# Local attention: odd probabilities normalised from PSUM, k normalisation and norm bounds on GpSimd, new step lists

**Profile.** One profiled execution on the slowest core, in us unless ns is written; L12 is line 12 of the kernel. 1 busy time (PEld: TensorE's weight loads), 2 busy tenths in 40 slices (PEclk: granted clock), 3 DMA queues, 4 the chain that ended last, 5 costly groups with the idle time before them and its releaser, 6 DMA issues. The chain is left out here.

```text
span 417.0 us, 9605 instructions; the slowest of 8 cores (407.3 to 417.0 us)
## 1 busy us (share of the span) xinstructions
PE 351.4 (84%) x3128; PEld 270.8 (65%) x3128; DVE 281.3 (67%) x746; ACT 291.1 (70%) x812; POOL 230.9 (55%) x298
## 2 busy tenths in 40 slices
PE   5377999999999999888659778989889888987745
PEld 5265666777777777565446657867767767766635
DVE  1544587666666666735388988898989889785231
ACT  1357687887888788853167758878879888877631
POOL 1173345374565544452787868585775788581210
PEclk9577799999999999989899989999999999998896
DMA  6784000000000320000212010111110101111010
GB/s 132 192 239 110 0 2 2 2 2 2 1 2 2 134 51 2 1 2 1 65 28 62 13 31 11 40 39 28 40 39 14 40 21 33 39 40 27 14 25 14
DMA packets 24361, 16.06 MB, mean 39 GB/s; under 512 B 13612, under 2 KB 21624, under 8 KB 24312
## 3 DMA queue, kind: packets, MB, share of 16 engines
q1 hardware_dynamic: 24136, 15.38, 15.0%
q10 hardware_dynamic: 176, 0.07, 0.1%
HBM read 9.13 MB, written 0.55 MB: 23 GB/s over the span
## 5 line engine op out<-in xcount | busy, mean ns | idle before, releaser
L331 POOL TENSOR_SCALAR f_causal_L<-f_causal_L,rinv 128x128 f32<-128x128 f32 (+3 forms) x128 | 65.3, 533 | 70.5 <-DVE rinv L543 70.5
L405 ACT ACTIVATE f_causal_L<-f_causal_L,nmax 128x256 f32<-128x256 f32 (+3 forms) x128 | 71.2, 560 | 22.8 <-DVE nmax L529 22.7
L529 DVE CUSTOM_DVE_ANT_0 f_causal_L<-bank,f_rows 128x256 f32<-128x256 f32 (+3 forms) x128 | 58.4, 479 | 22.4 <-PE bank L650 19.4
L1172 ACT ACTIVATE f_L<-bank,f_nmax,f_rn 128x128 f32<-128x128 f32 x128 | 56.9, 464 | 8.7 <-DVE f_nmax L1361 8.6
L1058 POOL TENSOR_TENSOR f_rn<-f_ssq,f_mhalf 128x16 f32<-128x16 f32 x16 | 46.6, 2915 | 20.4 <-DVE f_ssq L1337 10.1
L1038 POOL TENSOR_TENSOR f_causal_L<-f_rows 128x256 f32<-128x256 f32 x64 | 51.6, 827 | 3.5 <-DVE f_rows L1286 3.5
L672 PE MATMUL bank<-ident,f_causal_L 128*128 128x128 f32 x320 | 47.6, 282 | 3.7 <-DVE PT L232 3.4
L672 PEld LDWEIGHTS bank<-ident,f_causal_L 128*128 128x128 f32 x320 | 38.1, 145 | 14.3 <-issue 5.9
L694 PE MATMUL bank<-PT,v 128*64 128x512 f32 (+3 forms) x256 | 38.0, 439 | 0.4 <-DVE f_acc L565 0.4
L232 ACT ACTIVATE PT<-bank 128x512 f32<-128x512 f32 x48 | 28.4, 591 | 5.6 <-PE bank L672 5.4
L650 PE MATMUL bank<-k_hi,q_hi 64*128 64x128 f32 (+3 forms) x128 | 24.4, 370 | 6.8 <-DVE k_lo L496 4.7
(11 more groups left out here) (166 smaller groups left out, 955.0 us busy)
## 6 DMA issues: line engine op xcount, KB each, us to landing
f_causal_L<-f_causal_L SPq DMA_DIRECT2D x28, 128.0 KB, 2.3
f_rows<-bias_rows SPq DMA_DIRECT2D x4, 512.0 KB, 9.0
f_w_raw<-in_L_ffn_wqkv SPq DMA_DIRECT2D x1, 768.0 KB, 5.7
f_rows<-in_L_ffn_wqkv SPq DMA_DIRECT2D x1, 768.0 KB, 5.5
f_w<-in_L_ffn_w SPq DMA_DIRECT2D x2, 341.0 KB
f_acc<-in_L_attn_x SPq DMA_DIRECT2D x2, 256.0 KB, 7.2
f_causal_L<-in_L_attn_Wq SPq DMA_DIRECT2D x1, 512.0 KB, 9.3
f_causal_L<-in_L_attn_Wk SPq DMA_DIRECT2D x1, 512.0 KB, 7.6
```

Of the source, the lines that this page charges most:

```text
L331: nc.gpsimd.tensor_scalar(t, t, rinv[:, h % RING, a, i:i + 1], 1.0, ALU.mult, ALU.mult).then_inc(s_N, 1)
L405: nc.scalar.activation(t, t, ACT.Exp, bias=nmax[:, ep % RING, a, i:i + 1], scale=-1.0, accum_out=rsum[:, ep % RING, a, i:i + 1]).then_inc( ...
L529: nc.vector.tensor_tensor_reduce(out=L[:, p % RING, a, LOFF[i]:LOFF[i] + (i + 1) * P], in0=ps_s[a][i], in1=bias_tab[:, 2 * p + a, T - (i + ...
L1172: nc.scalar.activation(L[:, r, a, k, :], ps_s[a][:, k * P:k * P + P], ACT.Exp, bias=nmax[:, r, a, k:k + 1], scale=rn[:, r, 2 * k + a:2 * k ...
```

**Starting point.**

| | us |
|---|---|
| median of 3 runs | 417.65 (414.42 to 417.8) |
| span of the profiled execution, slowest core | 417.0 |
| spans of the other cores | 407.3 to 413.9 |
| busy: PE, DVE, ACT, POOL | 351.4, 281.3, 291.1, 230.9 |

**Computes.**

```python
xn = layernorm(x)                                   # x: (16, 512, 128), f32
x = x + causal_attn(xn) + ffn_ref(xn)               # causal_attn: 16 heads of 64, with a position bias

def _layer(x, ...):                                 # ffn_ref: two of these, 8 heads of 64
    h = shift_token(x)
    q, k, v = split_heads(h @ wqkv)                 # 128 -> 3 * 512
    q = l2norm(q) * qs; k = l2norm(k) * ksc
    q, k = rotary_xpos(q, k)
    o = local_attention(q, k, v)                    # window 64, looks one window back, softmax
    x = x + o @ wo
    h = layernorm(shift_token(x)) * lg + lb
    a, g = split(h @ w1 + b1)                       # 128 -> 2 * 341
    return x + (a * gelu(g)) @ w2 + b2

l2norm(t) = t / clip(norm(t), 1e-12)
```

**Change tried.**

- The exponentials of the odd heads are written back over the scores in PSUM, and VectorE multiplies them from there with the reciprocal sums into `L`. The next tile's scores wait for that multiplication (`probs_odd`) where they waited for the exponentials; the exponentials of the odd heads no longer wait for the transposes of an earlier tile, the multiplication does.
- `normalise_k` (k times its inverse norms, 128x512) and the clip of the sums of squares (128x16) go from VectorE to GpSimd; the clip becomes the first part of `norms`, and the squares wait for the sums, not for the clip.
- The lists of steps of SyncE, GpSimd, ScalarE, VectorE and TensorE are rewritten. Some steps of GpSimd's preparation of weights move to other slots. SyncE's list (shifted loads, window rows of v, stores) is left out below.

```diff
--- before.py
+++ after.py
@@ -496,7 +496,7 @@
                 nc.vector.tensor_tensor(tiles_of(lo[:, h % 2, :]), src, tiles_of(hi[:, h % 2, :].bitcast(F32)),
                                         ALU.subtract).then_inc(s_low, 1)
 
-            _, (input_low, rotary_products_q, rotary_products_k, sum_q, sum_k, clip, normalise_k) = transformer_vector(nc, dve, c, w)
+            _, (input_low, rotary_products_q, rotary_products_k, sum_q, sum_k) = transformer_vector(nc, dve, c, w)
             nc.vector.memset(ext[:, P + NREL:EXT], NEG).then_inc(s_ext, 2)
             dve.wait_ge(s_rel, 16)
             nc.vector.tensor_copy(ext[:, 0:P], ext[:, P:P + 1].to_broadcast([H, P])).then_inc(s_ext, 1)
@@ -578,7 +578,6 @@
 
                     sum_q(0)
                     sum_k(0)
-                    clip(0)
                     rotary_products_q(0)
                     rotary_products_k(0)
             pair_slots(dve, slot, 4)
@@ -1051,11 +1050,23 @@
     @steps
     def norms(g):
 
-        pool.wait_ge(att["ssq"], g + 1)
+        pool.wait_ge(att["ssum"], 2 * (g + 1))
+        pool.wait_ge(att["rn"], max(g - 1, 0))
+        nc.gpsimd.tensor_scalar(ssq[:, g % 2, :], w["ssum"][:], 1.0e-24, None, ALU.max).then_inc(att["ssq"], 1)
         for a in ("exp_even", "exp_odd"):
             pool.wait_ge(att[a], max(FC * (g - 1), 0))
         pool.wait_ge(att["kr"], max(g - 1, 0))
+        pool.wait_ge(att["ssq"], g + 1)
         nc.gpsimd.tensor_tensor(rn[:, g % 2, :], ssq[:, g % 2, :], w["mhalf"][:], ALU.pow).then_inc(att["rn"], 1)
+
+    @steps
+    def normalise_k(g):
+
+        pool.wait_ge(att["rn"], g + 1)
+        pool.wait_ge(att["k_rotated"], 2 * (g + 1))
+        kr = qkr[:, g % 2, 1].rearrange("p (h e) -> p h e", h=FH)
+        nc.gpsimd.tensor_tensor(kr, kr, rn[:, g % 2, FH:2 * FH].unsqueeze(2).to_broadcast([P, FH, DH]),
+                                ALU.mult).then_inc(att["kr"], 1)
 
     @steps
     def probs_even(g):
@@ -1090,27 +1101,35 @@
 
     def run():
         for s in range(SLOTS):
-            rotate_q(tile(s - 9, 0))
+            norms(tile(s - 9, 0))
+            if s == 14:
+                prepare_mlp(nc, pool, w, 1, 1)
+            rotate_k(tile(s - 9, 0))
+            scale(pair(s - 11))
+            normalise_k(tile(s - 9, 0))
+            probs_even(tile(s - 10, 1))
+            if s == 11:
+                prepare_mlp(nc, pool, w, 0, 1)
+            if s == 2:
+                prepare_attention(nc, pool, w, 1, 0)
+            rotate_q(tile(s - 9, 1))
+            norms(tile(s - 9, 1))
             if s == 12:
-                prepare_mlp(nc, pool, w, 1, 0)
+                prepare_attention(nc, pool, w, 1, 3)
+            rotate_k(tile(s - 9, 1))
+            low(pair(s - 11))
             if s == 10:
                 prepare_mlp(nc, pool, w, 0, 0)
-            join(pair(s - 11))
-            probs_even(tile(s - 10, 0))
-            if s == 15:
-                prepare_mlp(nc, pool, w, 1, 1)
-            norms(tile(s - 9, 0))
-            scale(pair(s - 11))
-            rotate_k(tile(s - 9, 0))
-            probs_even(tile(s - 10, 1))
-            if s == 10:
-                prepare_mlp(nc, pool, w, 0, 1)
-            rotate_q(tile(s - 9, 1))
-            low(pair(s - 11))
-            rotate_k(tile(s - 9, 1))
-            norms(tile(s - 9, 1))
-            if 2 <= s < 6:
-                prepare_attention(nc, pool, w, 1, s - 2)
+            normalise_k(tile(s - 9, 1))
+            rotate_q(tile(s - 8, 0))
+            probs_even(tile(s - 9, 0))
+            if s == 13:
+                prepare_mlp(nc, pool, w, 1, 0)
+            if s == 4:
+                prepare_attention(nc, pool, w, 1, 1)
+            join(pair(s - 10))
+            if s == 11:
+                prepare_attention(nc, pool, w, 1, 2)
     return run, (rotate_q, rotate_k, norms)
 
 
@@ -1131,7 +1150,7 @@
 
     def square(g, k):
         act.wait_ge(att[("q_done", "k_done")[k]], g + 1)
-        act.wait_ge(att["ssq"], max(g - 1, 0))
+        act.wait_ge(att["ssum"], max(2 * (g - 1), 0))
         nc.scalar.activation(sq[:, g % 2, k, :], (ps_q, ps_k)[k][:], ACT.Square).then_inc(
             att[("q_squared", "k_squared")[k]], 1)
 
@@ -1167,9 +1186,11 @@
 
         r = g % 2
         act.wait_ge(att["nmax"], g + 1)
-        act.wait_ge(att["PT_done"], max(2 * (g - 1), 0))
+        if a == 0:
+            act.wait_ge(att["PT_done"], max(2 * (g - 1), 0))
         for k in range(FC):
-            nc.scalar.activation(L[:, r, a, k, :], ps_s[a][:, k * P:k * P + P], ACT.Exp,
+            scores = ps_s[a][:, k * P:k * P + P]
+            nc.scalar.activation(L[:, r, 0, k, :] if a == 0 else scores, scores, ACT.Exp,
                                  bias=nmax[:, r, a, k:k + 1], scale=rn[:, r, 2 * k + a:2 * k + a + 1],
                                  accum_out=rsum[:, r, a, k:k + 1]).then_inc(att[("exp_even", "exp_odd")[a]], 1)
 
@@ -1232,30 +1253,30 @@
 
     def run():
         for s in range(SLOTS):
+            square_k(tile(s - 3, 0))
+            q_T_out(tile(s - 4, 1))
+            k_T_out(tile(s - 4, 1))
+            gelu(pair(s - 6), 0)
+            input_high(tile(s - 3, 1))
+            gelu(pair(s - 6), 1)
+            probs_out_even(tile(s - 4, 0))
+            square_q(tile(s - 3, 1))
             probs_out_odd(tile(s - 4, 0))
             gelu(pair(s - 6), 2)
             exps_even(tile(s - 4, 1))
+            exps_odd(tile(s - 4, 1))
             q_T_out(tile(s - 3, 0))
-            exps_odd(tile(s - 4, 1))
+            square_k(tile(s - 3, 1))
             k_T_out(tile(s - 3, 0))
-            square_k(tile(s - 3, 1))
+            weighed_out(tile(s - 4, 0))
+            input_high(tile(s - 2, 0))
+            probs_out_even(tile(s - 4, 1))
             affine(pair(s - 5))
-            input_high(tile(s - 2, 0))
-            weighed_out(tile(s - 4, 0))
-            probs_out_even(tile(s - 4, 1))
             probs_out_odd(tile(s - 4, 1))
             square_q(tile(s - 2, 0))
             exps_even(tile(s - 3, 0))
             exps_odd(tile(s - 3, 0))
             weighed_out(tile(s - 4, 1))
-            q_T_out(tile(s - 3, 1))
-            k_T_out(tile(s - 3, 1))
-            square_k(tile(s - 2, 0))
-            gelu(pair(s - 5), 0)
-            input_high(tile(s - 2, 1))
-            gelu(pair(s - 5), 1)
-            probs_out_even(tile(s - 3, 0))
-            square_q(tile(s - 2, 1))
     return run, (input_high, square_q, square_k)
 
 
@@ -1328,22 +1349,6 @@
     def sum_k(g):
 
         sums(g, 1)
-
-    @steps
-    def clip(g):
-
-        dve.wait_ge(att["ssum"], 2 * (g + 1))
-        dve.wait_ge(att["rn"], max(g - 1, 0))
-        nc.vector.tensor_scalar(ssq[:, g % 2, :], w["ssum"][:], 1.0e-24, None, ALU.max).then_inc(att["ssq"], 1)
-
-    @steps
-    def normalise_k(g):
-
-        dve.wait_ge(att["rn"], g + 1)
-        dve.wait_ge(att["k_rotated"], 2 * (g + 1))
-        kr = qkr[:, g % 2, 1].rearrange("p (h e) -> p h e", h=FH)
-        nc.vector.tensor_tensor(kr, kr, rn[:, g % 2, FH:2 * FH].unsqueeze(2).to_broadcast([P, FH, DH]),
-                                ALU.mult).then_inc(att["kr"], 1)
 
     @steps
     def maxima(g):
@@ -1376,8 +1381,8 @@
 
         inverse(g, 1)
         dve.wait_ge(att["rinv_odd"], g + 1)
-        a = L[:, g % 2, 1]
-        nc.vector.tensor_tensor(a, a, rinv[:, g % 2, 1].unsqueeze(2).to_broadcast([P, FC, P]),
+        dve.wait_ge(att["PT_done"], max(2 * (g - 1), 0))
+        nc.vector.tensor_tensor(L[:, g % 2, 1], ps_s[1][:].rearrange("p (k j) -> p k j", k=FC), rinv[:, g % 2, 1].unsqueeze(2).to_broadcast([P, FC, P]),
                                 ALU.mult).then_inc(att["probs_odd"], 1)
 
     @steps
@@ -1442,37 +1447,33 @@
 
     def run():
         for s in range(SLOTS):
-            maxima(tile(s - 2, 1))
+            sum_q(tile(s - 1, 1))
             gated(pair(s - 4), 2)
             statistics(pair(s - 3))
-            sum_q(tile(s - 1, 1))
+            values_out(tile(s - 1, 0))
             mlp_add(pair(s - 4))
             mlp_normalise(pair(s - 3))
-            values_out(tile(s - 1, 0))
             inverse_even(tile(s - 2, 1))
-            normalise_k(tile(s - 1, 0))
             rotary_products_q(tile(s - 1, 1))
             probs_odd(tile(s - 2, 1))
+            sum_k(tile(s - 1, 1))
             rotary_products_k(tile(s - 1, 1))
             input_low(tile(s, 0))
-            sum_k(tile(s - 1, 1))
-            clip(tile(s - 1, 1))
             maxima(tile(s - 1, 0))
+            add(tile(s - 2, 0))
+            values_out(tile(s - 1, 1))
             rotary_products_q(tile(s, 0))
-            add(tile(s - 2, 0))
-            normalise_k(tile(s - 1, 1))
-            values_out(tile(s - 1, 1))
+            sum_q(tile(s, 0))
             inverse_even(tile(s - 1, 0))
-            sum_q(tile(s, 0))
             probs_odd(tile(s - 1, 0))
+            sum_k(tile(s, 0))
             add(tile(s - 2, 1))
-            sum_k(tile(s, 0))
-            clip(tile(s, 0))
```

(31 more changed lines are left out.)

**Outcome.** Faster: a run takes 3.7% less time than it did.

| | before | after |
|---|---|---|
| median, us | 416.66 (4 runs) | 401.03 (4 runs, 399.43 to 402.77) |
| ratio | | 0.9625, 95% interval 0.958 to 0.9669 |
| span of the profiled execution, slowest core | 417.0 | 399.9 |

The change made the kernel 15.6 us faster.

The account below looks back on a forecast made before the run. VectorE's relief of 1.8 us per tile would leave TensorE's 10.0 us as the limit; half of its 1.4 us idle time, 0.7 us over some fourteen tiles, gives 10 us: likeliest 408 us, range 398 to 418.

Parts of the forecast that it names:

- VectorE's load: Transformer layers, per tile: VectorE, busy 10.5 us, would lose 1.8 us and fall to about 8.7 us.
- The three savings in instruction time: On VectorE per tile: k normalisation 0.94 us, clip 0.44, odd probabilities read from PSUM 0.45 (1.13 to 0.68).
- GpSimd's load: Per tile: GpSimd's 8.1 us plus a 128x512 multiply at 1.22 and a small clip at 0.3, about 9.6 us.
- The step that failed: TensorE idles 1.4 us per tile; about half, 0.7 us, comes back over some fourteen steady tiles, 10 us.
- TensorE's limit: Transformer layers: the limit passes from VectorE to TensorE's 10.0 us per tile, GpSimd and ScalarE close behind.
- The strongest way to the other side: GpSimd's power, clip and k normalisation set the period: 0.4 us more per tile, about 424 us; slower by over 1%: 0.15.
- The ends: Beginning ramp and end are latency chains and gain little; GpSimd's slower k normalisation behind its long power costs a bit.

**Why the prediction had the direction and too small a size.**

**What was forecast.** That VectorE, the fullest engine of the transformer layers (27.48 of 30 us busy), would lose 1.8 us per tile of 128 tokens; that TensorE at 10.0 us would then be the limit; and that about half of TensorE's 1.4 us of idle time per tile would come back, 0.7 us in 14 tiles, 10 us in all, for 408 us. The kernel went from 416.66 to 401.03 us.

**The main cause, as measured.** The time per tile fell from 11.32 to 10.19 us on the median core, over 15 steps 17 us, and the end gave 2 us back. Two things had to come together for it: less work on VectorE, and lists of steps on all engines that were ordered for that division of work. With the new division of work and the old lists the kernel took 414.3 us (11.11 us per tile), with the new lists and the old division 415.0 us (11.20). Singly they save 0.20 and 0.12 us per tile, together 1.13.

**VectorE's load: nearly held.** Its busy time was forecast to fall by 1.8 us, from 10.5 to 8.7 us per tile, and fell by 1.5, from 10.1 to 8.6. The three savings in instruction time were as forecast; instructions that follow one another directly overlap a little, so their sum is more than the busy time that goes with them. The odd probabilities read from PSUM took 0.692 us against 1.128 from SBUF; forecast was 0.68, taken from the rotary products, which have the same shape and source.

**GpSimd's load: too high.** Forecast were 9.6 us per tile, from 8.1 and a multiply at 1.22 and a clip at 0.3; measured were 8.9. The added operations took 1.04 and 0.25 us, and the old ones became shorter too: the rotations went from 0.842 to 0.731 us each (four per tile, so 0.44 us), the even probabilities from 1.220 to 1.041. The price was read from a kernel in which the two engines slowed each other.

**The step that failed: what of the idle time comes back, and by what.** That half of TensorE's 1.4 us of idle time would come back was an assumption with no row behind it, and it was made for the moved work alone; the rewritten lists got no term at all. By the moved work alone the pace gains 0.20 us per tile, not 0.7. Over twelve whole tiles TensorE's idle time per tile went from 1.54 us (9.93 busy of 11.47) to 0.69 (9.68 of 10.37), so 0.85 came back, a little over half. That the share came out so near is luck, as most of it needed the lists.

**TensorE's limit: somewhat too high.** The 10.0 us came from one stretch of 30 us, which holds no whole number of tiles, and the clock was taken as full. Over twelve tiles TensorE was busy 9.93 us per tile before, with a granted clock of 0.98 to 0.99 there, and 9.68 after, with 0.99 to 1.00. These 0.25 us, for which the forecast had no term, go with the clock: with the old lists and the new division of work, too, it was 9.67 to 9.70 us on the cores with 1.00, and 9.83 on those with 0.97. Together with the 0.85 us they are the 1.10 by which these tiles became shorter. The step was also taken 15 times and not 14, which is 1 us more.

**Why the relief alone does so little.** With the old lists and the new division of work no engine was busy over 9.7 us of a tile of 11.1, and VectorE had only 8.6. VectorE came early to the addition of the output projection and stood there, 9.2 us in 120, since the projection comes where it did before; and TensorE's weight loads stood 6.2 us waiting for the normalised k. I read this so: an engine that is relieved arrives earlier at its next fixed meeting with another engine, and the gain is had only where the meeting is moved too. With all the new lists the same two waits were 5.2 and 0.9 us. Exchanging the lists on two engines only shows how tight this is: with VectorE's and GpSimd's new and the others' old, 430.72 us, slower than before. With the other three new and these two old it took 415.16 us.

**Which part of the work counted.** With the new lists and clip and k normalisation back on VectorE the kernel took 409.4 us, that is 8 us more; with the odd probabilities back in SBUF it took 402.18 us, 1 us more, which is within what the intervals leave open. Useless sums of 1.34 us per tile added to VectorE, with GpSimd's work left as it was, gave 404.61 us. So half of the loss of pace with clip and k normalisation put back (0.28 of 0.57 us per tile) can be had from VectorE's time alone. That the other half goes with where these steps stand and what they wait for is argued and not shown. The place does count: the same k normalisation two or three steps later in VectorE's list took the kernel to 421.62 us, with TensorE waiting for it in every tile and a granted clock of 0.92 to 0.95 in place of 0.99 to 1.00, which by estimate is the larger part of the 12 us.

**The strongest way to the other side** was that GpSimd, with power, clip and k normalisation in one row, would set the pace and the kernel take 424 us. It did not: GpSimd is busy 8.9 of 10.3 us (9.2 of 10.4 over twelve tiles), and TensorE's weight loads waited for the normalised k 0.9 us in 120.

**The ends: the sign was right.** The forecast expected the beginning and the end to gain little, and perhaps to cost a bit through GpSimd's later k normalisation. The end cost 2 us, by another way: the last tile's exponentials start 3.65 us behind their bounds, before 1.6, as ScalarE's list has other steps ahead of them; the median tail grew from 32.4 to 34.4 us.

**Open.** Which of the moved steps in the lists matter most was not found: no smaller set than all lists was shown to work. Nor was a list made for the old division of work with equal care, so the 415.0 us of the new lists with the old division is one arrangement, not the best; and clip and k normalisation were tried at one place only in GpSimd's old list. How much of the gain is the granted clock was estimated (up to 4 us) and not measured by itself.

**What to carry to other kernels.**

Where in-order engines with nearly equal loads meet several times per tile, the busy time of the fullest engine tells that relief is possible, not what it brings; price the relief together with the order, and read in the waits which meeting comes next. When an operation moves to another engine, look for the rows of the operations that stay on both: their durations change as well, and a mean from the crowded kernel overstates the price. Test moves and order both singly and together before one of them is thrown away, as each may look worthless by itself (0.20 and 0.12 us per tile here, against 1.13). And look at the granted clock before a slowdown is put down to waits alone.

**What the runs showed of the hardware that was not expected.**

Multiplications with both operands in SBUF slow each other when VectorE and GpSimd run them at the same time, and this shows in their durations, not as idle time. Instructions that touch `f_L`, minimum, median and maximum in ns, first before and then after:

```profile
L1065 POOL TENSOR_TENSOR f_L<-f_L,f_rinv x16: 1037/1043/1411, 218.3 to 388.2; 128x512 f32<-128x512 f32 x16
...
L1380 DVE TENSOR_TENSOR f_L<-f_L,f_rinv x16: 691/1236/1462, 218.4 to 389.9; 128x512 f32<-128x512 f32 x16
```

```profile
L1385 DVE TENSOR_TENSOR f_L<-bank,f_rinv x16: 691/692/693, 212.6 to 370.4; 128x512 f32<-128x512 f32 x16
...
L1076 POOL TENSOR_TENSOR f_L<-f_L,f_rinv x16: 1030/1040/1052, 213.2 to 368.7; 128x512 f32<-128x512 f32 x16
```

VectorE's multiply took 0.69 us when undisturbed and up to 1.46; with the input in PSUM it took 0.691 to 0.693 every time, and GpSimd's was no longer stretched either. The Trainium skill, "SBUF — State Buffer", section "Who interferes with whom", states that a VectorE instruction with two SBUF inputs contends with a GpSimd instruction that reads SBUF, and that one with at most one SBUF input, outside the 2-port perf modes, does not. The rows here agree. What it is worth depends on how full VectorE is. With this one multiply back in SBUF VectorE was busy 0.33 us per tile longer and GpSimd 0.41, whose rotations took 0.823 us each instead of 0.731, and the tile took 0.09 us more. With clip and k normalisation on VectorE as well, the same multiply in SBUF cost 0.44 us per tile (11.20 against 10.76).

TensorE's clock can fall behind a wait, and the fall then costs time of its own. In the kernel with the k normalisation later in VectorE's list, TensorE stood 1.87 us, the granted clock was 0.50 (1.2 GHz) from 1 to 4 us later, and that tile took 14.4 us; a later tile of the same kind, on which the clock stayed at 1.00, took 12.95 us, with the same idle time as one that took 14.49 us at 0.88.
